# A graph and expert kernel on one core: message steps of 1024 edges with three buffers, and the steps written out on three engines

## The chip, the cores and the metric

The kernel runs on one core of a Trainium2 chip. The metric is the device time of one execution in microseconds, taken outside the profiler. Three runs of the kernel before gave 2313.3, 2310.8 and 2317.21 us, so the median is 2313.3 us. The profile is one further execution, recorded by the hardware profiler.

## The reference, cut to what matters

Four layers run over 2500 nodes of 256 features: a graph layer with attention, a layer of routed experts, a second graph layer with a dense block behind it, and a last layer of experts. There are 80,000 edges from `src` to `dst`, sorted by `dst`, and both graph layers use the same edges. What the change touches is the last part of each graph layer, the weighted sum of the source rows of all edges into one node:

```
msg = alpha[:, :, None] * h[edge_src]                      # layer 0, 4 heads of 64
agg = jax.ops.segment_sum(msg, edge_dst, num_segments=N)
...
msg = Vh[src] * a[:, :, None]                              # layer 1, 8 heads of 32
attn = jax.ops.segment_sum(msg, dst, num_segments=N)
```

## The kernel before, in words

**The edges.** A tile is 128 edges, one in each partition. There are 625 tiles. A group is GT = 4 tiles, 512 edges, and there are NG = 157 groups. The nodes lie in NT = 20 tiles of 128. Because the edges are sorted by destination, the work is a staircase: a step is one group against one node tile. Where a group holds the border between two node tiles it is gone through a second time, with the next node tile. So there are NS = 157 - 1 + 20 = 176 steps in each layer. `front` works out a table on the chip (`s.steps`: ring slot, node tile, group, and the node tile of the late addition of each step) and a second one (`s.release`: through which step a quad of tiles is used up).

**The rows.** A quad is 8 tiles, two groups. POOL fetches the source rows of a quad with eight indirect gathers (`gather_quad`, L892), one for each tile, from a table in memory into a ring of eight quads (`e_ring`). In some turns of the ring every second quad isn't gathered then: its rows were gathered in an earlier stage and stored in memory in order (`ahead`), and SP brings them into the ring with one large transfer of 1 MB (L1259). These are 20 quads of layer 0 (turns 1 to 5 of the ring) and 32 quads of layer 1 (turns 1 to 8). POOL waits for the sums of an earlier quad before it writes over its place, at most seven quads back. SP reports the quads that have landed (`rows_landed`, L1272); the last full quad is reported in two halves.

**The step (`pass_messages`, L1158 to L1369).** For step n:
- VectorE builds `pick`, a matrix of zeros and ones for each tile that says which edge goes to which node (L1333). In layer 1 it builds half of the tiles (`OURS`), and ScalarE the other half out of an absolute value and a Relu (L1288, L1297, L1305).
- ScalarE copies the weights of the group to PSUM (L1292) and in layer 1 appends eight more columns to the message (L1302).
- VectorE waits for the product of step n - LATE and adds it to the sums of its node tile (L1342). LATE is 4.
- VectorE multiplies the gathered rows by the weights, which gives `msg` (L1347).
- TensorE multiplies `pick` by `msg`, one product for each tile, summed in one PSUM bank (L1366). A product of 4-byte floats shows as two MATMUL records in the trace.

There are DEPTH = LATE + 1 = 5 buffers each of `pick`, `msg` and of the PSUM bank. In layer 1 `pick` lies in the upper half of `s.xn` (`LENT`, node tiles 10 to 19), whose content waits in memory meanwhile; SP loads the lower half back at the start of the phase (`loads`, L1250), and the upper half comes back at the start of the dense block (L2239), where TensorE reads it at L2425.

**The loops.** `staged` (L1215) writes out the first six steps and runs the other 170 as a hardware loop of 17 turns with 10 steps in each, on VectorE, ScalarE and TensorE. In the loop the step number is a register, so each wait for "n steps done" is worked out in registers and compared, and each engine loads its values from `s.steps` by a register address.

## Time and profile before

| | us |
|---|---|
| median of three runs | 2313.3 |
| lowest and highest run | 2310.8, 2317.2 |
| span of the profiled execution | 2738.8 |
| message phase of layer 0 in it | 391 to 1083 |
| message phase of layer 1 in it | 1893 to 2454 |

The profiled execution has no other time than its span, from the first to the last instruction. It is 425.5 us longer than the median. "Busy" is time in which an engine computes; register, branch and semaphore instructions are not counted. "Idle" beside a row is the time the engine stood still just before that instruction, with what ended the idle time. "issue" is idle time for which the profile shows no wait. DVE is VectorE, ACT is ScalarE, PE is TensorE and PEld its weight loads; a name with q behind it (DVEq) is the engine's sequencer, which reads the instructions and does the register work.

### The profile page before, as it was taken

Reading aid. Unit: us, or ns where it says so; the run is one execution under the profiler, and the core shown is the slowest. Engines: PE = TensorE matmul, PEld = TensorE weight load, DVE = VectorE, ACT = ScalarE, POOL = GpSimd, SP = SyncE. Lnnn points to the kernel's source line nnn. Section 1 sums busy time; section 2 is a strip of 40 time slices with the busy share of each in tenths; the row PEclk is TensorE's granted clock in tenths of the full one; section 3 lists DMA queues with packets and bytes.
Section 4 is the critical chain, followed back from the end, with each engine's and each line's share of the span. In section 5 each row is a group of like instructions: output and inputs, shape, how many; then the busy total and the mean of one; then the engine's idle time right before and its main releaser. Section 6 shows DMA issues by size and latency. Waiting matters only on the chain. (4 is left out here: it accounts for less than half of the span.)

```text
span 2738.8 us, 38544 instructions
## 1 busy us (share of the span) xinstructions
PE 1679.5 (61%) x9983; PEld 1342.2 (49%) x9983; DVE 1652.3 (60%) x2687; ACT 833.9 (30%) x2134; POOL 1444.6 (53%) x1557
## 2 busy tenths in 40 slices
PE   4367534677655544486655777504477767767688
PEld 4255423455543433486544566403355545545577
DVE  6455763677654545676424655796366657668675
ACT  3144210000000000465212222205355545534454
POOL 3655676655656664526155555477665655530050
PEclk8599857788876776588777999856689888878899
DMA  4535544555423333344152545454555555331010
GB/s 137 183 101 159 178 140 123 170 174 157 120 81 92 95 92 106 112 142 131 51 175 81 163 154 160 161 190 128 157 166 170 172 164 158 106 101 32 4 43 31
DMA packets 132988, 346.47 MB, mean 127 GB/s; under 512 B 39881, under 2 KB 66521, under 8 KB 119347
## 3 DMA queue, kind: packets, MB, share of 16 engines
q0 software_dynamic: 66144, 180.94, 23.5%
q1 hardware_dynamic: 63407, 158.51, 16.5%
q10 hardware_dynamic: 3364, 6.16, 0.7%
q8 instruction: 31, 0.51, 0.1%
q14 instruction: 42, 0.34, 0.0%
HBM read 262.24 MB, written 83.28 MB: 126 GB/s over the span
## 5 line engine op out<-in xcount | busy, mean ns | idle before, releaser
L1366 PE MATMUL ms_ps_m<-ms_msg,ms_pick 128*128 128x260 f32 x1408 | 415.6, 458 | 287.1 <-issue 199.8
L892 POOL DMA_INDIRECT e_ring<-table,e_index x465 | 442.6, 952 | 252.2 <-issue 137.6
L1347 DVE TENSOR_TENSOR ms_msg<-e_ring,ms_ps_w 128x1040 f32<-128x1040 f32 (+1 forms) x352 | 436.6, 1240 | 141.8 <-issue 128.0
L1366 PEld LDWEIGHTS ms_ps_m<-ms_msg,ms_pick 128*128 128x128 f32 x1408 | 313.0, 229 | 389.7 <-issue 332.2
L1366 PE MATMUL ms_ps_m<-ms_msg,all_xn 128*128 128x272 f32 x1408 | 386.0, 437 | 191.5 <-issue 167.1
L892 POOL DMA_INDIRECT e_ring<-table,l_index x369 | 353.9, 959 | 227.3 <-issue 111.1
L1366 PEld LDWEIGHTS ms_ps_m<-ms_msg,all_xn 128*128 128x128 f32 x1408 | 290.0, 212 | 287.3 <-issue 218.9
L767 PE MATMUL sc_ps_e<-sc_keys,sc_hot 125*128 125x100 bf16 (+1 forms) x3840 | 322.7, 241 | 168.6 <-DVE all_xn L712 141.7
L767 PEld LDWEIGHTS sc_ps_e<-sc_keys,sc_hot 125*128 125x128 bf16 x3840 | 276.8, 104 | 238.8 <-issue 123.4
L934 POOL DMA_INDIRECT w_staged<-table,l_stage_index x256 | 257.3, 1005 | 183.5 <-issue 66.9
L670 ACT ACTIVATE sc_rows<-sc_ps_b 125x512 bf16<-125x512 f32 x320 | 171.2, 598 | 433.6 <-PE sc_ps_b L755 251.8
L712 DVE TENSOR_REDUCE all_xn<-sc_ps_e 128x800 f32 (+1 forms) x240 | 234.7, 984 | 108.8 <-remote 64.2
L1292 ACT ACTIVATE ms_ps_w<-all_xn 128x16 f32 x176 | 33.0, 187 | 660.0 <-DVE ms_msg L1347 386.8
L1342 DVE TENSOR_TENSOR all_acc<-all_acc,ms_ps_m 128x260 f32 (+1 forms) x352 | 149.9, 426 | 134.0 <-issue 68.1
L1333 DVE SCALAR_TENSOR_TENSOR ms_pick<-graph_dst_col,graph_tile_base,ms_ps_lane 128x512 f32<-128x512 f32 x176 | 130.8, 743 | 134.8 <-issue 129.5
L934 POOL DMA_INDIRECT e_ring<-table,e_stage_index x160 | 159.3, 996 | 94.7 <-PE sc_ps_e L767 49.0
L707 DVE TENSOR_SCALAR sc_hot<-sc_rows,all_node_of 125x1024 bf16<-125x1024 bf16 x160 | 80.5, 504 | 140.2 <-PE sc_ps_e L767 88.9
L1333 DVE SCALAR_TENSOR_TENSOR all_xn<-graph_dst_col,graph_tile_base,ms_ps_lane 128x256 f32<-128x256 f32 x176 | 83.8, 476 | 117.5 <-issue 116.5
L755 PE MATMUL sc_ps_b<-sc_pair,sc_which 128*128 (+1 forms) x320 | 109.0, 422 | 47.9 <-DMA sc_pair<-src_pair 24.5
L1297 ACT ACTIVATE ms_gap<-graph_lane_row,ms_offset 128x128 f32<-128x128 f32 x352 | 120.4, 389 | 14.8 <-issue 11.2
L2688 POOL TENSOR_TENSOR all_xn<-all_xn,last_b 128x256 f32<-128x256 f32 x20 | 19.4, 1009 | 186.1 <-DVEq L2630 186.1
L1305 ACT ACTIVATE all_xn<-ms_gap,ms_one 128x256 f32<-128x256 f32 x176 | 89.1, 506 | 12.1 <-DMA dst_scores<-all_score 7.7
(513 smaller groups left out, 2743.3 us busy)
## 6 DMA issues: line engine op xcount, KB each, us to landing
ahead<-w_staged SPq DMA_DIRECT2D x32, 1056.0 KB
e_ring<-ahead SPq DMA_DIRECT2D x32, 1056.0 KB
ahead<-e_ring SPq DMA_DIRECT2D x20, 1040.0 KB
e_ring<-ahead SPq DMA_DIRECT2D x20, 1040.0 KB
e_ring<-table,e_index POOLq DMA_INDIRECT x465
all_acc<-ahead SPq DMA_DIRECT2D x27, 256.0 KB
ahead<-all_acc SPq DMA_DIRECT2D x27, 256.0 KB
e_ring<-table,l_index POOLq DMA_INDIRECT x369
```

Of the source, the lines that this page charges most:

```text
L670: act.activation(rows[0:KEYS, q, half * HALF:(half + 1) * HALF], ps_b[(2 * q + half) % 4][0:KEYS, :], ACT.Copy).then_inc(rows_kept, 1)
L712: dve.tensor_reduce(edge[:, bass.ds(it * ITEM + sub * SL, SL), :], found, AX.X, ALU.max).then_inc(picked, 1)
L755: pe.matmul(ps_b[(2 * i + half) % 4][:, :], which[:, :], b[:, i, half * HALF:(half + 1) * HALF], start=True, stop=True).then_inc(spread, 1)
L767: mm = pe.matmul(ps_e[lane][:, t * SLOT:t * SLOT + C], hot[0:KEYS, q % HOTS, cols], keys[0:KEYS, part, :, :].rearrange("p g h -> p (g h)") ...
L892: pool.indirect_dma_start(out=g.ring[:, slot * QUAD + i // GT, i % GT, :], out_offset=None, in_=s.table[:, :], in_offset=bass.IndirectOffs ...
L934: pool.indirect_dma_start(out=stage.rows[:, b, t, :], out_offset=None, in_=s.table[:, :], in_offset=bass.IndirectOffsetOnAxis(ap=stage.ind ...
L1297: wide = act.activation(gap[:, t - OURS, :], s.lane_row[:, :], ACT.Abs, bias=offset[:, t:t + 1])
L1305: act.activation(pick[:, b, OURS:GT, :], gap[:, :, :], ACT.Relu, scale=-1.0, bias=one[:, 0:1]).then_inc(late_pick_ready, 1)
L1333: dve.scalar_tensor_tensor(out=pick[:, b, 0:OURS, :], in0=s.dst_col[:, bass.ds(group * GT, GT)][:, 0:OURS].unsqueeze(2).broadcast_to([P, O ...
L1342: dve.tensor_tensor(into, into, ps_m[(q - LATE) % DEPTH][:, 0:W], ALU.add).then_inc(added, 1)
L1347: dve.tensor_tensor(msg[:, b, :, 0:R].rearrange("p t (h o) -> p t h o", h=H), ring[:, bass.ds(slot, 1), :, :].rearrange("p a t (h o) -> p ...
L1366: mm = pe.matmul(ps_m[b][:, 0:W], pick[:, b, t, :], msg[:, b, t, :], start=t == 0, stop=t == GT - 1)
```

## The change

Groups become 1024 edges, so that a group is a quad; the buffers of a step go from five to three, the late addition from four steps to two; and the loops of `staged` are gone on VectorE, ScalarE and TensorE. There are then 79 groups and NS = 78 + 20 = 98 steps in each layer. POOL's and SP's loops over the quads stay. The number of gathers, the ring (64 tiles) and the transfers of 1 MB stay as they are. The last full quad is no longer reported in halves. In layer 1 `s.xn` now lends 16 node tiles instead of 10, for the three picks of VectorE and the third message buffer; ScalarE's picks lie in buffers of their own and in `s.is_last`. So SP loads back 4 node tiles at the start of the phase instead of 10, and 16 instead of 10 at L2239.

```
-GT = 4
+GT = 8
-LATE = 4
-QUAD = 2
-FULL = NG // QUAD
+LATE = 2
+FULL = NG - 1
...
-LENT = slice(NT // 2, NT)
+LENT = slice(NT - 16, NT)
...
         def staged(eng, iteration, last):
 
-            unroll = COPIES * DEPTH
-            first = DEPTH + (NS - DEPTH) % unroll
-            for n in range(first):
-                iteration(n, n, n)
-            with eng.Fori(0, (NS - first) // unroll) as turn:
-                for q in range(unroll):
-                    iteration(turn * unroll + (first + q), first + q, None)
-            for n in range(NS, last):
-                iteration(n, n, n)
+            for n in range(last):
+                iteration(n)
...
+            halves = [lent[:, b * OURS * P:(b + 1) * OURS * P] for b in range(DEPTH)]
+            pick = [half.rearrange("p (t j) -> p t j", j=P) for half in halves]
+            lates, msgs = m.sb("late_pick", [P, DEPTH - 1, GT - OURS, P]), m.sb("msg", [P, DEPTH - 1, GT, W])
...
-                elif isinstance(turn, int) and (turn, slot) == LAST:
-
-                    sp.wait_ge(row_in[slot % SETS], order.before(turn, slot, True) * (16 * QUAD * GT) + 16 * GT)
-                    sp.sem_inc(rows_landed, 1)
-                    sp.wait_ge(row_in[OTHER % SETS], order.before(turn, OTHER, True) * (16 * QUAD * GT) + 16 * GT)
-                    sp.sem_inc(rows_landed, 1)
-                    return
...
-            def iteration(n, q, fixed):
-                b = q % DEPTH
+            def iteration(n):
+                b = n % DEPTH
...
                 for t in range(GT):
-                    mm = pe.matmul(ps_m[b][:, 0:W], pick[:, b, t, :], msg[:, b, t, :], start=t == 0, stop=t == GT - 1)
+                    mm = pe.matmul(ps_m[b][:, 0:W], pick[b][:, t, :] if t < OURS else late_pick[b][:, t - OURS, :], msg[b][:, t, :], start=t == 0, stop=t == GT - 1)
```

## Rows read from the trace of the kernel before

**Rows 1.** The head of the page.

```profile
span 2738.8 us, 38544 instructions
```

**Rows 2.** Windows: stretch, length, busy of PE, PEld, DVE, ACT, POOL (count), clock, DMA, GB/s.

```profile
500.00:715.00 215.00, 151.29 (x564) 113.79 (x563) 152.28 (x211) 13.12 (x70) 128.14 (x141) 0.87 0.51 162
715.00:1083.00 368.00, 207.94 (x695) 157.91 (x693) 189.13 (x259) 15.74 (x84) 229.27 (x247) 0.75 0.32 87
1990.00:2340.00 350.00, 252.75 (x947) 189.30 (x946) 232.70 (x360) 196.27 (x713) 203.35 (x225) 0.87 0.52 165
```

**Rows 3.** Groups by line, layer 0's phase, 391 to 1083: busy us, mean ns, idle.

```profile
L892 POOL DMA_INDIRECT e_ring<-table,e_index x448 | 425.3, 949 | 246.7 <-issue 132.8 <-PE ms_ps_m L1366 70.8 <-remote 43.1
L1366 PE MATMUL ms_ps_m<-ms_msg,ms_pick 128*128 128x260 f32 x1408 | 415.6, 458 | 287.1 <-issue 199.8 <-DVE ms_msg L1347 83.4
...
L1347 DVE TENSOR_TENSOR ms_msg<-e_ring,ms_ps_w 128x1040 f32<-128x1040 f32 x176 | 216.8, 1232 | 89.9 <-issue 81.5 <-remote 4.1 <-SPq L1272 3.9
L1333 DVE SCALAR_TENSOR_TENSOR ms_pick<-graph_dst_col,graph_tile_base,ms_ps_lane 128x512 f32<-128x512 f32 x175 | 130.0, 743 | 133.3 <-issue 128.0 <-SPq L1272 5.0
L1342 DVE TENSOR_TENSOR all_acc<-all_acc,ms_ps_m 128x260 f32 x175 | 73.5, 420 | 82.8 <-remote 40.9 <-issue 39.9 <-PE ms_ps_m L1366 1.5
```

**Rows 4.** Groups by line, layer 1's phase, 1893 to 2454.

```profile
L1366 PE MATMUL ms_ps_m<-ms_msg,all_xn 128*128 128x272 f32 x1408 | 386.0, 437 | 191.5 <-issue 167.1 <-ACT all_xn L1305 17.9 <-remote 6.4
L892 POOL DMA_INDIRECT e_ring<-table,l_index x339 | 321.9, 950 | 217.8 <-issue 102.4 <-PE ms_ps_m L1366 93.2 <-remote 21.9
...
L1347 DVE TENSOR_TENSOR ms_msg<-e_ring,ms_ps_w 128x1056 f32<-128x1056 f32 x176 | 219.8, 1249 | 51.8 <-issue 46.4 <-remote 4.0 <-ACT ms_ps_w L1292 1.2
L1297 ACT ACTIVATE ms_gap<-graph_lane_row,ms_offset 128x128 f32<-128x128 f32 x351 | 120.1, 389 | 14.8 <-issue 11.2 <-remote 2.5 <-ACT ms_offset L1288 1.1
...
L1333 DVE SCALAR_TENSOR_TENSOR all_xn<-graph_dst_col,graph_tile_base,ms_ps_lane 128x256 f32<-128x256 f32 x175 | 83.3, 476 | 117.5 <-issue 116.5 <-ACT ms_ps_w L1292 0.9
```

**Rows 5.** Timeline, layer 0: start us, us, instruction; the picks of two steps.

```profile
602.01 0.74 DVE L1333 SCALAR_TENSOR_TENSOR ms_pick<-graph_dst_col,graph_tile_base,ms_ps_lane 128x512 f32<-128x512 f32 x1
...
604.15 0.74 DVE L1333 SCALAR_TENSOR_TENSOR ms_pick<-graph_dst_col,graph_tile_base,ms_ps_lane 128x512 f32<-128x512 f32 x1
```

**Rows 6.** Timeline, layer 1: the picks of two steps.

```profile
2109.61 0.47 DVE L1333 SCALAR_TENSOR_TENSOR all_xn<-graph_dst_col,graph_tile_base,ms_ps_lane 128x256 f32<-128x256 f32 x1
...
2111.52 0.48 DVE L1333 SCALAR_TENSOR_TENSOR all_xn<-graph_dst_col,graph_tile_base,ms_ps_lane 128x256 f32<-128x256 f32 x1
```

**Rows 7.** Line 1347 in 850 to 856: ns min/median/max, first and last start.

```profile
L1347 DVE TENSOR_TENSOR ms_msg<-e_ring,ms_ps_w x3: 1230/1230/1230, 850.8 to 855.1; 128x1040 f32<-128x1040 f32 x3
L1347 DVEq FUSED_REGOPS  x2: 57/57/57, 851.9 to 853.4; - x2
```

**Rows 8.** Line 1347 in 856 to 881, the same columns.

```profile
L1347 DVE TENSOR_TENSOR ms_msg<-e_ring,ms_ps_w x4: 1230/1234/1237, 855.1 to 878.5; 128x1040 f32<-128x1040 f32 x4
L1347 DVEq FUSED_REGOPS  x3: 696/710/712, 856.7 to 880.6; - x3
```

**Rows 9.** DMA queues in 500 to 700: packets, MB, share of 16 engines.

```profile
q8 instruction: 1, 0.02, 0.0%
```

**Rows 10.** Timeline, the last gathers and sums of layer 1 and the dense block.

```profile
2435.15 0.95 POOL L892 DMA_INDIRECT e_ring<-table,l_index  x1 [0.99 <-PE ms_ps_m L1366]
...
2451.87 0.44 DVE L1342 TENSOR_TENSOR all_acc<-all_acc,ms_ps_m 128x272 f32 x1 [0.82 <-PE ms_ps_m L1366]
2453.70 0.44 DVE L1342 TENSOR_TENSOR all_acc<-all_acc,ms_ps_m 128x272 f32 x1 [1.40 <-PE ms_ps_m L1366]
...
2457.34 1.21 SPq L2239 DMA_DIRECT2D all_xn<-normalized  x1
...
2473.74 0.63 ACT L160 ACTIVATE dense_o_high<-w_o 128x512 fp32r<-128x512 f32 x1 [17.18 <-DMA w_bn_b<-L_gnn_bn_b]
...
2483.80 4.53 PE L2425 MATMUL dense_ps<-all_ident,all_xn 128*128 128x128 f32 x40
```

**Rows 11.** Timeline, TensorE late in layer 0: one step's eight records.

```profile
1062.51 3.83 PE L1366 MATMUL ms_ps_m<-ms_msg,ms_pick 128*128 128x260 f32 x8 [5.23 <-issue]
```

More of the change, by code:

```diff
@@ L642, in looked_up @@
             def looked_up(turn, j):
-                if isinstance(turn, int) and (turn, j) == (0, 2 * QUAD * GT):
+                if isinstance(turn, int) and (turn, j) == (0, 2 * GT):
                     pool.wait_ge(moved, 1)
                     return True
-                items = j * each // (STAGES * QUAD * GT)
-                more = j == 0 or items > (j - 1) * each // (STAGES * QUAD * GT)
+                items = j * each // (STAGES * GT)
+                more = j == 0 or items > (j - 1) * each // (STAGES * GT)
                 if isinstance(turn, int) and (turn == 0 or turn * each + items <= late):
@@ L853, in landed, with gather_quad @@
     def landed(self, pool, turn, slot):
-        pool.wait_ge(self.row_in[slot % SETS], self.order.before(turn, slot, True) * (16 * QUAD * GT))
+        pool.wait_ge(self.row_in[slot % SETS], self.order.before(turn, slot, True) * (16 * GT))
     def take_indices(self, pool, s, turn, half):
         pool.sem_inc(self.quad_begun, 1)
-        columns = SETS * QUAD * GT
+        columns = SETS * GT
         pool.tensor_copy(self.index[:, half, :], s.src_col[:, bass.ds(turn * (2 * columns) + half * columns, columns)]).then_inc(self.index_ready, 1)
-def gather_quad(pool, s, g, turn, slot, groups, free=None):
-    tiles = groups * GT if groups == QUAD else LEFT_TILES
+def gather_quad(pool, s, g, turn, slot, tiles, free=None):
     quad = turn * RQ + slot
@@ L887, in gather_quad @@
     for i in range(tiles):
-        if isinstance(turn, int) and (turn, slot) == LAST and i == GT:
-            g.landed(pool, turn, OTHER)
-        column = slot % SETS * (QUAD * GT) + i
-        group_in = g.row_in[(OTHER if isinstance(turn, int) and (turn, slot) == LAST and i >= GT else slot) % SETS]
-        pool.indirect_dma_start(out=g.ring[:, slot * QUAD + i // GT, i % GT, :], out_offset=None, in_=s.table[:, :],
-                                in_offset=bass.IndirectOffsetOnAxis(ap=g.index[:, slot // SETS, column:column + 1], axis=0)).then_inc(group_in, 16)
+        column = slot % SETS * GT + i
+        pool.indirect_dma_start(out=g.ring[:, slot, i, :], out_offset=None, in_=s.table[:, :],
+                                in_offset=bass.IndirectOffsetOnAxis(ap=g.index[:, slot // SETS, column:column + 1], axis=0)).then_inc(g.row_in[slot % SETS], 16)
 class Stage:
@@ L974, in staged_rows @@
 def staged_rows(s, width):
-    quad = P * QUAD * GT * width
-    return s.ahead[0:s.ahead.shape[0] // quad * quad].rearrange("(a p f) -> a p f", p=P, f=QUAD * GT * width)
+    quad = P * GT * width
+    return s.ahead[0:s.ahead.shape[0] // quad * quad].rearrange("(a p f) -> a p f", p=P, f=GT * width)
 def store_ahead(sp, s, stage, i, b):
-    tiles = QUAD * GT
+    tiles = GT
     sp.wait_ge(stage.staged[b], (i + (STAGES - b)) * (16 * tiles // STAGES))
@@ L1237, in lead, with gather @@
                 return max(NEARBY, FAR - (turn - (order.turns + 1)) * RQ - slot // 2)
-            def gather(turn, slot, groups):
+            def gather(turn, slot, tiles):
                 if not order.is_ahead(turn, slot):
-                    gather_quad(pool, s, g, turn, slot, groups, lambda quad: pool.wait_ge(summed, steps_through(nc, s, ENG.Pool, quad - lead(turn, slot))))
+                    gather_quad(pool, s, g, turn, slot, tiles, lambda quad: pool.wait_ge(summed, steps_through(nc, s, ENG.Pool, quad - lead(turn, slot))))
             quads(pool, gather)
@@ L1253, in _, with report @@
             lead = min(3, order.spacing - 1)
[L1255 removed]
+            def report(turn, slot, tiles):
                 if slot + lead < RQ and order.is_ahead(turn, slot + lead):
[L1257 removed]
+                    i = order.ahead_index(turn, slot + lead)
                     sp.wait_ge(msg_ready, steps_through(nc, s, ENG.SP, turn * RQ + (slot + lead) - RQ))
[L1259 removed]
+                    sp.dma_start(ring[:, slot + lead, :, :].rearrange("p t f -> p (t f)"),
                                  staged_rows(s, D + H)[bass.ds(i, 1), :, :].rearrange("a p f -> p (a f)")).then_inc(ahead_in, 16)
@@ L1299, in iteration @@
                 if TAILS:
-                    if later(fixed, DEPTH):
+                    if n >= DEPTH:
                         act.wait_ge(summed, n - (DEPTH - 1))
-                    act.activation(msg[:, b, :, R:W], most[:, bass.ds(group * GT, GT), :], ACT.Copy).then_inc(tail_ready, 1)
+                    act.activation(msg[b][:, :, R:W], most[:, bass.ds(group * GT, GT), :], ACT.Copy).then_inc(tail_ready, 1)
                 if OURS < GT:
                     act.wait_ge(gap_set, n + 1)
-                    act.activation(pick[:, b, OURS:GT, :], gap[:, :, :], ACT.Relu, scale=-1.0, bias=one[:, 0:1]).then_inc(late_pick_ready, 1)
+                    act.activation(late_pick[b], gap[:, :, :], ACT.Relu, scale=-1.0, bias=one[:, 0:1]).then_inc(late_pick_ready, 1)
             act.wait_ge(between.back_copied, backs)
@@ L2919, in graph_layers @@
                 w.w1, w.w2_low = e.sb("w1", [P, X, KB, D], side="right"), e.sb("w2_low", [P, X, KB, D], F32R, side="right")
-            staged = g.sb("staged", [P, STAGES * QUAD, GT, D + H], side="right")
+            staged = g.sb("staged", [P, STAGES, GT, D + H], side="right")
             rows[1].into(staged[:, :, :, :])
```

86 lines of the change are left out of this document (41 added, 45 removed).

## The prediction

> **What bounds the kernel now.** I read the windows first, then the groups by line of each message phase, then the timeline of a few steps and the sequencer's rows. The two message phases take 692 and 561 us of a span of 2738.8 us [rows 1, 3, 4], and the change hardly touches anything else. In neither phase is one engine busy throughout: from 500 to 715 us DVE works 152 of 215 us and PE 151, later in layer 0 POOL works 229 of 368 us [rows 2].
>
> POOL's row says what a phase can't go below. In layer 0 its 448 gathers are busy for 425.3 us with 132.8 us of short "issue" gaps between them, which is 1.246 us for each gather and 9.97 us for a quad of eight [rows 3]. The rest of its idle time is 70.8 us until TensorE has summed an older quad and 43.1 us until rows have landed. In layer 1 it is 424.3 us for 339 gathers, 1.25 us each, and 93.2 us of waits for sums [rows 4]. So POOL has 164 us of waits that quicker steps could give back, and no more: the other waits are its own.
>
> How fast are the steps when nothing disturbs them? In layer 0 they come every 2.14 us [rows 5]. Their three DVE instructions last 743 + 420 + 1232 = 2395 ns and overlap a little, so DVE sets that pace. In layer 1 they come every 1.91 us [rows 6], and at the end of the phase, where DVE only waits for TensorE, two sums are 1.83 us apart [rows 10]. DVE and TensorE are nearly level there.
>
> Between such stretches there are others in which DVE stands still with "issue" beside it: 249 us in layer 0 (81.5 + 128.0 + 39.9) and over 160 us in layer 1 [rows 3, 4]. The sequencer's row shows what these are. From 850 to 856 a register instruction of the message line lasts 57 ns and three messages are made in 6 us; from 856 to 881 the same instruction lasts 710 ns, and only four are made in 25 us [rows 7, 8]. Every register or wait instruction costs 0.7 us there, whichever it is.
>
> **Does that belong to the kernel or to its recording?** This decides most. The profiled execution is 425.5 us longer than the median. If an execution without the recorder had neither the waits for sums that these stretches cause (70.8 + 93.2) nor the gaps of 0.3 us between gathers (132.8 + 102.4), that would be 399 us less, nearly all of it. I therefore take both as the recorder's, with some doubt. The sum below is made against the profiled execution's own times, from its undisturbed stretches, and then laid on the median as a difference; for the span itself I expect another result, below.
>
> **The change part by part.** Let a pair be two quads, one gathered and one brought by the large transfer. Steps grow from 176 to 98 in a layer, and tiles gone through from 176 x 4 = 704 to 98 x 8 = 784, since the 19 border groups are now twice as large. An average pair has 4.48 steps before and 2.48 after.
>
> *Step, layer 0.* The pick grows by 512 elements. 256 elements last 476 ns and 512 last 743 [rows 3, 4], so 512 more cost 0.53 us. The message grows by 1040 elements; 1040 last 1232 ns, and the 780 elements between it and the addition's 260 (420 ns) cost 812, so 1.04 ns each and 1.08 us. The addition stays. A step is 2.14 + 0.53 + 1.08 = 3.75 us. TensorE needs 1.83 us for 272 columns, some 1.75 for 260, so 3.5 for a double step: DVE still sets the pace. A pair goes from 4.48 x 2.14 = 9.59 to 2.48 x 3.75 = 9.30 us.
>
> *Step, layer 1.* DVE: 1.91 + 0.27 + 1.10 = 3.28 us. ScalarE gets two more absolute values of some 0.34 to 0.39 us and a longer Relu, about 2.9 us in all. TensorE: 2 x 1.83 = 3.66 us. So the pace passes from DVE to TensorE, and a pair goes from 4.48 x 1.91 = 8.56 to 2.48 x 3.66 = 9.08 us. The larger border steps, not the buffers, cost that. With three buffers the message of step n waits for the sum of n - 2; after that sum DVE has the addition and the message to do, about 2.8 us, while TensorE has 3.66 us of work in step n - 1, so it isn't starved. Behind that wait on DVE the message and next pick queue, and TensorE waits for them; the margin is 0.9 us.
>
> *Where it counts.* With gathers of 0.949 us a gathered quad costs POOL 7.6 us, less than a pair of steps. Then the steps set the pace in the pairs: 20 in layer 0, 20 x (9.30 - 9.59) = -6 us, and 32 in layer 1, 32 x (9.08 - 8.56) = +17 us. The other quads are all gathered, 7.6 us each against 1.24 x 3.75 = 4.7 us of steps, and stay with POOL. With gathers of 1.246 us POOL's 9.97 us cover both, and the difference is 0. I take the first, for the reason above, and keep both ends.
>
> *Loops.* With the step number a constant, register work in the sequencer falls from roughly two steps' worth for 1024 edges to less than one. In the undisturbed stretches the sequencer runs ahead of the engine and steps follow each other without a gap, so this is costed at nothing; the cover is DVE's 2.14 us. Here the trace and a rule differ. In 200 us from 500 to 700, some seven turns of every loop, one instruction packet of 16 KB was moved on the queue that the row shows [rows 9], so the loop bodies are not fetched again. The Trainium skill, Runtime: NRT & Kernel Launch, Instruction fetch mechanics, says that "Branching breaks sequential prefetch" and that kernels prefer to be unrolled. By that rule each turn would pay a stall and writing it out would gain; I leave this to the first rival. Straight code must be fetched, some thousand instructions more; bounds: 0, as code comes in ahead of its use, to some microseconds a layer.
>
> *Ends.* After the last gather of layer 1 at 2435.2 the last sum is made at 2453.7 [rows 10]. The last steps are now double, the last full quad isn't handed over in halves, and TensorE's drain grows by 1.83 us; two late additions fewer give a little back. I take +3 us for each layer (bounds 0 and 5).
>
> *Lent tiles.* The load back at L2239 is issued at 2457.3 and its data read at 2483.8 [rows 10], 26 us later; 6 more tiles are 60% more bytes and fit. The loads queued behind it on SP's queue hold ScalarE until 2473.7, so 0 to 3 us; I take 0. SP's load at the phase's start shrinks and was hidden.
>
> **Sum:** -6 + 17 + 6 = +17 us, so 2313.3 + 17 = 2330 us.
>
> **Rival 1, faster: the slow sequencer stretches are real.** Then each DVE instruction on the queue costs 0.7 us for a good part of the phase, and halving their number for 1024 edges gives back about half of POOL's 164 us: 2313 - 80 = 2233; from -40 (2273) to all of it, -164 (2149), as the floor of POOL's row. The same price holds if a loop turn is what stalls. For it: DVE's "issue" idle time is large. Against it: the 399 of 425 us. Chance 0.28.
>
> **Rival 2, no change: POOL covers the steps.** A gather takes 1.14 us or more outside the profiler, from where POOL's quad exceeds the 9.08 us of a pair. Then only the ends are left: +6, 2319 us. Chance 0.27.
>
> **Rival 3, slower by more: TensorE's clock.** TensorE has no slack left in layer 1. Late in layer 0, after 5.2 us of standing still, one step lasts 3.83 us instead of 1.75 [rows 11]: the lower of its two levels, 1.2 GHz. A double step there lasts 7.7 us, and each wait for rows now holds back twice the work. If one in ten of the 98 steps of both layers falls to it where it is on the path, that is 20 x 2 = 40 us for half the excess: 2353 and more. Chance 0.07; the granted clock in the busy stretches is 0.87 [rows 2].
>
> My forecast has 0.38. In it the steps set the pace in the pairs.
>
> **How the numbers follow.** A measurement here can't tell less than 0.3%, 7 us, from no change. Slower by more comes from most of the forecast (0.32), rival 3 (0.07) and the upper side of rival 2 (0.05): 0.44. Same comes from the rest of rival 2 (0.18) and the lower side of the forecast (0.05): 0.23. Faster comes from rival 1 (0.28) and from a little where the doubled instructions save more than I see: 0.33. The forecast's own range is 2315 to 2345; as cases of both signs have weight, the range goes down to 2240, near rival 1's price, and up to 2348.
>
> **What would show it.** In the changed profile: 98 steps in each layer; undisturbed layer 0 messages 3.75 us apart with a message of 2.31 us and a pick of 1.28; in layer 1 3.66 us apart, with TensorE without gaps. The span itself should fall more than the time, to some 2660 us, since the recorder has fewer register instructions to slow down, and POOL's waits for sums should shrink from 164 us. If the median falls with the span, rival 1 is right and my reading of the slow stretches wrong. If layer 1's steps come faster than 3.6 us, the TensorE term is wrong. If additions wait for TensorE while it stands still, three buffers are too few.

## The result, and the profile after

| | kernel before | changed kernel |
|---|---|---|
| median, runs | 2314.9 us, 5 runs | 2334.0 us, 5 runs (2325.6 to 2342.2) |
| ratio | 1 | 1.0081, 95% interval 1.0057 to 1.0105 |
| profiled execution: its own time, span | 2738.8 us (span) | 2330.3, 2328.6 us |

The change makes the kernel slower by 19 us, 0.8%. The median lies 4 us above the forecast. But the span fell to 2328.6 us and not to some 2660, and it differs from the execution's own time by under 2 us. The profiled execution of the kernel before, on which [rows 1 to 11] rest, had been lengthened nearly everywhere, as the first experiment shows; the one of the changed kernel was not.

The groups by line of the changed kernel, layer 0's message phase, from 303 to 905 us (they answer to [rows 3]):

```profile
L884 POOL DMA_INDIRECT e_ring<-table,e_index x465 | 440.2, 947 | 141.5 <-issue 140.1 <-POOL e_index L857 0.8 <-DMA e_ring<-table,e_index 0.3
L1347 PE MATMUL ms_ps_m<-ms_msg,ms_pick 128*128 128x260 f32 x1568 | 430.1, 439 | 189.2 <-issue 146.0 <-DVE ms_msg L1328 42.8
...
L1328 DVE TENSOR_TENSOR ms_msg<-e_ring,ms_ps_w 128x2080 f32<-128x2080 f32 x98 | 227.3, 2319 | 210.8 <-SPq L1253 210.8
L1314 DVE SCALAR_TENSOR_TENSOR ms_pick<-graph_dst_col,graph_tile_base,ms_ps_lane 128x1024 f32<-128x1024 f32 x97 | 123.8, 1276 | 0.0
L1323 DVE TENSOR_TENSOR all_acc<-all_acc,ms_ps_m 128x260 f32 x98 | 41.3, 421 | 24.6 <-PE ms_ps_m L1347 24.6
```

And layer 1's, from 1555 to 2042 us (they answer to [rows 4]):

```profile
L884 POOL DMA_INDIRECT e_ring<-table,l_index x369 | 349.5, 947 | 115.9 <-issue 113.2 <-PE ms_ps_m L1347 1.5 <-POOL l_index L857 0.8
L1328 DVE TENSOR_TENSOR ms_msg<-e_ring,ms_ps_w 128x2112 f32<-128x2112 f32 x66 | 155.1, 2350 | 79.8 <-SPq L1253 79.7
```

Two things are to be seen. POOL is never idle for long: its gathers and the 0.30 us behind each of them make up the phase, 440.2 + 141.5 = 581.7 us from 303.3 to 888.5 (the rest are the copies of the indices), and 349.5 + 115.9 = 465.4 us in layer 1. Sums hold it back for 1.5 us in layer 1, where [rows 4] had 93.2, and not at all in layer 0, where [rows 3] had 70.8. The row's "issue" beside them is the 0.30 us, once for each gather. And VectorE's idle time ends at SP's line 1253, the report that rows have landed: 210.8 us in layer 0. The steps wait for rows, and rows don't wait for steps.

The steps themselves look as forecast. Undisturbed ones in layer 0, the timeline of VectorE:

```profile
560.27 2.32 DVE L1328 TENSOR_TENSOR ms_msg<-e_ring,ms_ps_w 128x2080 f32<-128x2080 f32 x1
...
564.02 2.32 DVE L1328 TENSOR_TENSOR ms_msg<-e_ring,ms_ps_w 128x2080 f32<-128x2080 f32 x1
```

and in layer 1, where each addition waits for TensorE:

```profile
1831.67 0.44 DVE L1323 TENSOR_TENSOR all_acc<-all_acc,ms_ps_m 128x272 f32 x1 [0.30 <-PE ms_ps_m L1347]
...
1835.34 0.44 DVE L1323 TENSOR_TENSOR all_acc<-all_acc,ms_ps_m 128x272 f32 x1 [0.31 <-PE ms_ps_m L1347]
```

Messages are 3.75 us apart in layer 0 (forecast 3.75), sums 3.67 us apart in layer 1 (forecast 3.66). Such stretches are short; then rows are late again.

Where do the 19 us lie, then? In the ends. The timeline of layer 1's end in the changed kernel, from the last gather on (it answers to [rows 10]):

```profile
2023.67 0.95 POOL L884 DMA_INDIRECT e_ring<-table,l_index  x1 [0.30 <-issue]
```

```profile
2025.32 2.35 DVE L1328 TENSOR_TENSOR all_xn<-e_ring,ms_ps_w 128x2112 f32<-128x2112 f32 x1 [6.63 <-SPq L1253]
...
2028.60 2.35 DVE L1328 TENSOR_TENSOR ms_msg<-e_ring,ms_ps_w 128x2112 f32<-128x2112 f32 x1
...
2033.98 0.44 DVE L1323 TENSOR_TENSOR all_acc<-all_acc,ms_ps_m 128x272 f32 x1 [2.38 <-PE ms_ps_m L1347]
2034.34 2.35 DVE L1328 TENSOR_TENSOR ms_msg<-e_ring,ms_ps_w 128x2112 f32<-128x2112 f32 x1
2037.65 0.44 DVE L1323 TENSOR_TENSOR all_acc<-all_acc,ms_ps_m 128x272 f32 x1 [0.96 <-PE ms_ps_m L1347]
2041.31 0.44 DVE L1323 TENSOR_TENSOR all_acc<-all_acc,ms_ps_m 128x272 f32 x1 [3.23 <-PE ms_ps_m L1347]
2042.07 0.24 DVE L2239 TENSOR_SCALAR dense_loop<-all_score 128x160 f32<-128x160 f32 x1 [0.32 <-PEq L2953]
```

```profile
2027.77 3.96 PE L1347 MATMUL ms_ps_m<-all_xn 128*128 128x272 f32 x8 [6.08 <-issue]
...
2033.67 2.00 PE L1347 MATMUL ms_ps_m<-ms_msg,all_xn 128*128 128x272 f32 x8
```

The last gather ends at 2024.62. Three double steps are still to come behind it, two of the last full quad and the one of the last group, which has one real tile of eight. TensorE has stood still for 6.08 us, and the first of its sums takes 5.90 us (2027.77 to 2033.67) where the next takes 3.67. The windows (stretch, length, busy times of PE, PEld, DVE, ACT and POOL, granted clock, DMA share, GB/s) show at what clock:

```profile
2026.00:2031.00 5.00, 3.23 (x7) 2.52 (x8) 5.00 (x5) 2.19 (x7) 0.00 (x0) 0.50 0.00 0
2033.00:2042.00 9.00, 8.17 (x36) 6.45 (x34) 3.58 (x4) 0.00 (x0) 0.00 (x0) 1.00 0.00 0
```

The granted clock is 0.50 during the first sum, the lower of TensorE's two levels (1.2 GHz), and 1.00 during the others (2.4 GHz). The next stage begins at 2042.07, 17.45 us after the last gather.

### The profile page after: what moved, and what is told of

It reads as the page before. It is cut to its first block and busy times, and to the rows that moved or that the text cites. A ratio compares the mean times of both kernels' runs of the same rounds, so it can differ in the third digit from the quotient of the medians.

```text
span 2328.6 us, 34451 instructions
## 1 busy us (share of the span) xinstructions
PE 1652.1 (71%) x10303; PEld 1367.6 (59%) x10303; DVE 1626.7 (70%) x2218; ACT 768.8 (33%) x1783; POOL 1459.3 (63%) x1557
## 5 line engine op out<-in xcount | busy, mean ns | idle before, releaser
L1328 DVE TENSOR_TENSOR ms_msg<-e_ring,ms_ps_w 128x2080 f32<-128x2080 f32 (+1 forms) x164 | 382.4, 2332 | 290.6 <-SPq L1253 290.5
L884 POOL DMA_INDIRECT e_ring<-table,e_index x465 | 440.2, 947 | 141.5 <-issue 140.1
L1347 PEld LDWEIGHTS ms_ps_m<-ms_msg,ms_pick 128*128 128x128 f32 x1568 | 340.7, 222 | 278.3 <-issue 215.7
L884 POOL DMA_INDIRECT e_ring<-table,l_index x369 | 349.5, 947 | 115.9 <-issue 113.2
L763 PE MATMUL sc_ps_e<-sc_keys,sc_hot 125*128 125x100 bf16 (+1 forms) x3840 | 292.1, 230 | 20.7 <-DVE all_xn L708 17.5
L708 DVE TENSOR_REDUCE all_xn<-sc_ps_e 128x800 f32 (+1 forms) x240 | 236.0, 985 | 18.3 <-PE sc_ps_e L763 12.1
L1347 PE MATMUL ms_ps_m<-ms_msg,all_xn 128*128 128x272 f32 x528 | 147.7, 427 | 73.3 <-issue 41.0
L1347 PEld LDWEIGHTS ms_ps_m<-ms_msg,all_xn 128*128 128x128 f32 x528 | 107.1, 206 | 103.5 <-issue 80.6
L1347 PE MATMUL ms_ps_m<-ms_msg,ms_late_pick 128*128 128x272 f32 x528 | 136.5, 403 | 0.0
L1314 DVE SCALAR_TENSOR_TENSOR ms_pick<-graph_dst_col,graph_tile_base,ms_ps_lane 128x1024 f32<-128x1024 f32 x98 | 125.0, 1276 | 1.1 <-issue 1.1
L1323 DVE TENSOR_TENSOR all_acc<-all_acc,ms_ps_m 128x260 f32 (+1 forms) x196 | 84.0, 429 | 59.5 <-PE ms_ps_m L1347 59.4
L1347 PEld LDWEIGHTS ms_ps_m<-ms_msg,ms_late_pick 128*128 128x128 f32 x528 | 104.5, 198 | 23.3
L1328 DVE TENSOR_TENSOR all_xn<-e_ring,ms_ps_w 128x2112 f32<-128x2112 f32 x32 | 75.2, 2350 | 44.5 <-SPq L1253 44.3
```

Of the source, the lines that this page charges most:

```text
L708: dve.tensor_reduce(edge[:, bass.ds(it * ITEM + sub * SL, SL), :], found, AX.X, ALU.max).then_inc(picked, 1)
L763: mm = pe.matmul(ps_e[lane][:, t * SLOT:t * SLOT + C], hot[0:KEYS, q % HOTS, cols], keys[0:KEYS, part, :, :].rearrange("p g h -> p (g h)") ...
L884: pool.indirect_dma_start(out=g.ring[:, slot, i, :], out_offset=None, in_=s.table[:, :], in_offset=bass.IndirectOffsetOnAxis(ap=g.index[:, ...
L1314: dve.scalar_tensor_tensor(out=pick[b], in0=s.dst_col[:, bass.ds(group * GT, GT)][:, 0:OURS].unsqueeze(2).broadcast_to([P, OURS, P]), scal ...
L1323: dve.tensor_tensor(into, into, ps_m[(n - LATE) % DEPTH][:, 0:W], ALU.add).then_inc(added, 1)
L1328: dve.tensor_tensor(msg[b][:, :, 0:R].rearrange("p t (h o) -> p t h o", h=H), ring[:, bass.ds(slot, 1), :, :].rearrange("p a t (h o) -> p ...
```

## The experiments

All are ratios to the kernel before, whose own median over these sessions was between 2312.9 and 2314.5 us. The "theory of the ends" is that POOL's gathers set the pace within both phases, so that only what follows the last gather counts.

**The kernel before, once more.** No edit.

> The kernel before once more, for a second profile of it. If the recorder lengthened the first one, its span can differ from 2738.8 us while the time stays at 2313 us. If the slow register instructions (0.7 us each) belong to the kernel, they are there again and the time without the recorder shows them too. Nothing in the computation is changed.

It took 2309.3 us with a span of 2307.5 us: this recording lengthened nothing. The groups by line of layer 0's phase, from 301 to 895 us:

```profile
L892 POOL DMA_INDIRECT e_ring<-table,e_index x465 | 440.3, 947 | 141.6 <-issue 136.5 <-PE ms_ps_m L1366 4.0 <-POOL e_index L861 0.8
...
L1347 DVE TENSOR_TENSOR ms_msg<-e_ring,ms_ps_w 128x1040 f32<-128x1040 f32 x176 | 217.4, 1235 | 214.6 <-SPq L1272 213.4 <-SPq L1268 0.6 <-SPq L1266 0.6
```

The sequencer's row of the message line in it, 790 to 881 us (it answers to [rows 8]; ns min/median/max):

```profile
L1347 DVEq FUSED_REGOPS  x22: 57/57/57, 797.3 to 879.1; - x22
```

The register instructions of 710 ns are gone, so they are no part of the kernel. The kernel before was timed 79 times beside the experiments, and no execution took longer than 2323.2 us. Whether it was the recorder that lengthened the first profiled execution to 2738.8 us, or something else that disturbed this one execution, is not shown. The 0.3 us between gathers are still there: they are the kernel's. The prediction had taken both for the recorder's, and they are different things. POOL already set the pace before the change: it waits 4.0 us for sums in this phase and 3.3 us in layer 1's, while VectorE waits over 200 us for rows. This execution is the yardstick for all that follows. From the last gather to the next stage it takes, by POOL's row in layer 0 and by POOL's and VectorE's rows in layer 1:

```profile
895.05 0.13 POOL L1486 IOTA moe_region<- 128x8 f32 x1 [8.25 <-POOLq L2972]
...
2016.04 0.95 POOL L892 DMA_INDIRECT e_ring<-table,l_index  x1 [0.30 <-issue]
```

```profile
2017.83 1.25 DVE L1347 TENSOR_TENSOR ms_msg<-e_ring,ms_ps_w 128x1056 f32<-128x1056 f32 x1 [1.15 <-SPq L1268]
...
2019.74 1.25 DVE L1347 TENSOR_TENSOR ms_msg<-e_ring,ms_ps_w 128x1056 f32<-128x1056 f32 x1
...
2024.08 0.24 DVE L2258 TENSOR_SCALAR dense_loop<-all_score 128x160 f32<-128x160 f32 x1 [0.34 <-PEq L2972]
```

8.25 us in layer 0 and 2024.08 - 2016.99 = 7.09 in layer 1. In the changed kernel POOL's row in layer 0 is:

```profile
905.17 0.13 POOL L1467 IOTA moe_region<- 128x8 f32 x1 [16.72 <-POOLq L2953]
```

So the ends grew by 8.5 and 10.4 us, 18.9 together. The gathers, from the phase's first to the end of the last, take 585 us in layer 0 in both kernels, and 467 and 469 us in layer 1. The ends come out within 1 us of each other in all profiled executions of kernels that have the same last steps. The stages between are less steady: from the end of layer 0's phase to layer 1's first gather it was 643 to 664 us, whichever the kernel. So the 18.9 us fit the 19 us between the medians, but a difference of two spans can't be accounted for to the microsecond.

In layer 0 of the kernel before, the steps are not the last to end. VectorE's last addition there ends at 893.65, and the next stage waits for POOL, whose queue closes the phase with a DRAIN instruction that lasts until 894.8 (ns min/median/max, first and last start):

```profile
L2972 POOLq DRAIN  x1: 22970/22970/22970, 871.8 to 871.8; - x1
```

That is 8.0 us behind the last gather. In the changed kernel POOL's drain ends at 896.4, again 8.0 us behind the last gather, and the steps end at 904.9.

**The steps written out, at 512 edges.** The kernel before, with the loops alone gone.

```
-            unroll = COPIES * DEPTH
-            first = DEPTH + (NS - DEPTH) % unroll
-            for n in range(first):
-                iteration(n, n, n)
-            with eng.Fori(0, (NS - first) // unroll) as turn:
-                for q in range(unroll):
-                    iteration(turn * unroll + (first + q), first + q, None)
-            for n in range(NS, last):
+            for n in range(last):
                 iteration(n, n, n)
```

> The kernel before with the steps of 512 edges written out without loops on the three engines, and nothing else. Theory of the code (straight code costs instruction fetches): +10 us or more, most of the 19. Theory of the ends (POOL's gathers set the pace everywhere, and the larger last steps of each phase cost the rest): 0, within 5 us. The Runtime page's rule that unrolling avoids stalls would make it faster than before.

2312.0 us, ratio 1.0012 (0.9996 to 1.0029). Writing the steps out neither costs nor gains anything that can be measured.

**The loops kept, at 1024 edges.** The changed kernel with 15 turns of six steps on VectorE, ScalarE and TensorE.

```
-            for n in range(last):
-                iteration(n)
+            unroll = COPIES * DEPTH
+            first = DEPTH + (NS - DEPTH) % unroll
+            for n in range(first):
+                iteration(n, n, n)
+            with eng.Fori(0, (NS - first) // unroll) as turn:
+                for q in range(unroll):
+                    iteration(turn * unroll + (first + q), first + q, None)
...
```

> The changed kernel with its loops back (15 turns of 6 steps), steps of 1024 edges and three buffers kept. Theory of the ends, and the theory that TensorE sets the pace in layer 1: as slow as the changed kernel, +15 to +20 us over before. Theory of the code: back to within 7 us of before.

2333.6 us, ratio 1.0110 (1.0086 to 1.0133): all of the loss is there with the loops kept. It belongs to the larger steps and what came with them. The instruction queues' rows of the profile's page show what code was fetched (packets, MB, share), before, and then in the changed kernel:

```profile
q8 instruction: 31, 0.51, 0.1%
q14 instruction: 42, 0.34, 0.0%
```

```profile
q8 instruction: 54, 0.88, 0.2%
q14 instruction: 66, 0.54, 0.1%
```

The straight code brings 47 packets more on the two queues, and no time that can be measured is lost with them. With 1.0012 at 512 edges, and 1.0110 looped against 1.0081 written at 1024, no gain from unrolling shows here either. In the trace of the kernel before, a turn of ten steps has 136 instructions on VectorE, 44 on ScalarE and 187 on TensorE's two queues, and from 303 to 888 us only 7 packets of code are moved, where the changed kernel has 27.

The Trainium skill, Runtime: NRT & Kernel Launch, Instruction fetch mechanics, says that "Branching breaks sequential prefetch" and that kernels prefer to be unrolled. It gives the stall to a taken branch whose target isn't in the window of two pages, which are 256 instructions each. The turns above are shorter than two pages, and the trace agrees: the loops turn without their code being fetched again.

**One product more in each step.** The changed kernel with a ninth matrix product into a bank that nobody reads.

```
                 for t in range(GT):
+                    if t == GT - 1:
+                        pe.matmul(ps_more[:, 0:W], pick[b][:, 0, :], msg[b][:, 0, :], start=True, stop=True)
```

> The changed kernel with a ninth product in each step on TensorE, into a PSUM bank that nobody reads, so the result stays the same: 0.23 us more for each of 196 steps. If the steps set the pace in the pairs of quads (my forecast), the 52 pairs of 2.48 steps cost 30 us more than the changed kernel. If POOL's gathers at 1.25 us each set it, at most the last steps show it: below 5 us more.

2333.4 us, ratio 1.0106 (1.0081 to 1.0132), against 2334.0 and 1.0081 for the changed kernel itself. Undisturbed sums in layer 1 are now 4.13 us apart and not 3.67:

```profile
1833.24 0.44 DVE L1324 TENSOR_TENSOR all_acc<-all_acc,ms_ps_m 128x272 f32 x1 [0.77 <-PE ms_ps_m L1350]
...
1837.37 0.44 DVE L1324 TENSOR_TENSOR all_acc<-all_acc,ms_ps_m 128x272 f32 x1 [0.77 <-PE ms_ps_m L1350]
```

So a product costs a step 0.46 us, twice what the expectation said, as each product is two records. By the forecast's mechanism that would have cost 32 x 2.48 x 0.46 = 37 us in the pairs of layer 1 alone. The gathers of layer 1 take 467.5 us, no more than before, and the time is where it was; only the two ends are longer, by 1.5 and 2.0 us, as no gathers cover the steps there. The forecast's mechanism, that a step of 3.66 us sets layer 1's pace, is refuted by that.

**The last quad whole, at 512 edges.** The kernel before, with the last full quad reported once.

```
-LAST = FULL // RQ, FULL % RQ - 1
+LAST = None
```

> The kernel before, except that the last full quad of each layer is reported as a whole and not in two halves, as the changed kernel has it. By the theory that the 19 us are lost in the two ends, behind the last gather: the last gathers' halves are two steps of 2.1 us later, so about 2.5 us more per layer, +5 us (2318), ratio 1.001 to 1.003, and the stretch from the last gather to the next stage grows by 2 to 3 us in each layer. By the rival that the ends are lost in the double step alone: no difference.

2323.9 us, ratio 1.0036 (1.0021 to 1.0051): 8 us, more than expected. The ends, POOL in layer 0, then POOL and VectorE in layer 1:

```profile
900.95 0.13 POOL L1486 IOTA moe_region<- 128x8 f32 x1 [11.72 <-POOLq L2972]
...
2031.80 0.94 POOL L892 DMA_INDIRECT e_ring<-table,l_index  x1 [0.30 <-issue]
```

```profile
2033.60 1.25 DVE L1347 TENSOR_TENSOR ms_msg<-e_ring,ms_ps_w 128x1056 f32<-128x1056 f32 x1 [6.13 <-SPq L1272]
...
2044.83 0.24 DVE L2258 TENSOR_SCALAR dense_loop<-all_score 128x160 f32<-128x160 f32 x1 [0.34 <-PEq L2972]
```

11.7 and 12.1 us instead of 8.25 and 7.09: 3.5 and 5.0, 8.5 us together. Four small steps instead of two are left behind the last gather, and VectorE and TensorE have stood still for 6 us first. The windows of the two ends, this kernel's and the yardstick's:

```profile
889.00:901.00 12.00, 8.68 (x32) 7.02 (x32) 9.29 (x15) 0.44 (x3) 0.28 (x2) 0.86 0.06 17
2033.00:2045.00 12.00, 8.95 (x32) 6.93 (x32) 8.79 (x15) 3.06 (x11) 0.00 (x0) 0.86 0.04 11
```

```profile
887.00:895.00 8.00, 5.05 (x21) 3.44 (x19) 4.99 (x8) 0.00 (x0) 0.00 (x0) 1.00 0.07 17
2017.00:2024.00 7.00, 6.16 (x27) 4.49 (x25) 4.82 (x8) 0.48 (x2) 0.00 (x0) 1.00 0.08 21
```

The granted clock is 1.00 in both ends of the yardstick, where the first half's steps keep TensorE busy, and 0.86 here, after the 6 us in which it did nothing. In layer 1 of the yardstick TensorE does stand still, for 4.25 us, but the steps that follow at a clock of 0.50, from 2009 to 2014, are over before the last gather ends. So the halves bring two things: less work behind the last gather, and a TensorE that is at its 2.4 GHz when it comes. How the 8.5 us divide between the two was not tested.

**A short last step, at 1024 edges.** The changed kernel, with the last step made for its one real tile.

```
+                    tiles = LEFT_TILES if n == NS - 1 else GT
...
-                for t in range(GT):
+                for t in range(tiles):
```

> The changed kernel, except that the last step makes its message and its sum for the one tile that exists and not for eight. By the theory of the ends the message falls from 2.3 us to 0.3 and the sum from 3.6 or more to 0.5, both on the last chain of each layer: 4 to 5 us less per layer, 8 to 10 less in all (2324 to 2326, ratio to the kernel before 1.005). By the rival that the 19 us are lost in the middle of the phases, in the steps: at most 2 us less.

2331.8 us, ratio 1.0060 (1.0035 to 1.0085). The other kernels with the changed kernel's steps are at 1.0081 to 1.0110; the intervals overlap. The ends are cleaner, POOL's rows:

```profile
903.82 0.13 POOL L1469 IOTA moe_region<- 128x8 f32 x1 [14.69 <-POOLq L2955]
...
2027.46 0.95 POOL L884 DMA_INDIRECT e_ring<-table,l_index  x1 [0.30 <-issue]
```

14.7 us for 16.7 in layer 0, and 15.4 for 17.45 in layer 1, where the next stage begins at 2043.85: 4.0 us less together, half of what was expected. That is read from one profiled execution of each kernel; the times are too close to show it. TensorE's rows in layer 1 show what was given back:

```profile
2031.55 3.96 PE L1349 MATMUL ms_ps_m<-all_xn 128*128 128x272 f32 x8 [6.04 <-issue]
...
2038.25 2.00 PE L1349 MATMUL ms_ps_m<-ms_msg,all_xn 128*128 128x272 f32 x8
```

The first step now takes 6.70 us (2031.55 to 2038.25) and not 5.90. The granted clock is 0.50 from 2031 to 2037 and so for nearly all of it, where in the changed kernel it was back at 1.00 before the first step was over. The shorter last step is not the reason: in the kernel with the ninth product, whose last step is no shorter, the granted clock is 0.50 from 2031 to 2036 too. What the reason is stays open. The message, 1.9 us shorter, was hidden behind the sums anyway, so that only TensorE's part of the last step came off the end. And the last two additions are now 0.9 us apart, the last one waiting for the one ahead of it and not for its sum.

**A short last step, at 512 edges.** The same edit to the kernel before.

> The kernel before, with the same edit: the last step, which has one real tile of four, made for one tile alone. By the theory of the ends 1 us of message and 1.3 us of sum fall away in each layer: 4 to 5 us less than before (2309, ratio 0.998). By the rival that DVE or the loads behind the phase set the end: no difference.

2315.3 us, ratio 0.9998 (0.9980 to 1.0015), ends of 8.25 and 6.98 us. Nothing, and the expected gain of 4 to 5 us was wrong. The trace shows two limits. VectorE's rows in layer 0:

```profile
893.01 0.42 DVE L1342 TENSOR_TENSOR all_acc<-all_acc,ms_ps_m 128x260 f32 x1 [0.44 <-PE ms_ps_m L1368]
893.87 0.42 DVE L1342 TENSOR_TENSOR all_acc<-all_acc,ms_ps_m 128x260 f32 x1 [0.44 <-DVE all_acc L1342]
```

and POOL's drain:

```profile
L2974 POOLq DRAIN  x1: 22970/22970/22970, 873.0 to 873.0; - x1
```

The last additions stay 0.87 us apart, now waiting for each other where they had waited for the last sum, so that they end only 0.5 us sooner behind the last gather (887.95): 6.3 us and not 6.85. And even that is not seen at the end, because POOL's drain lasts until 895.9, 8.0 us behind the last gather, as in the yardstick. In layer 1 it lasts until 2020.8, 6.7 us behind the last gather, and the next stage begins 0.3 us later, where the yardstick's had begun 0.4 us behind its drain.

**Three buffers, at 512 edges.**

```
-LATE = 4
+LATE = 2
```

> The kernel before with LATE at 2 instead of 4: three buffers of messages and picks and three banks, each addition two steps after its step, steps still of 512 edges in loops. By the theory that the middle of the phases goes at POOL's pace and the ends alone count: no difference, or up to 2 us less since two late additions fewer stand behind the last message of each layer. By the rival that three buffers are too few and additions wait for sums: slower by over 5 us.

2313.7 us, ratio 1.0001 (0.9988 to 1.0013). VectorE stands still for 39.2 us ahead of its additions in layer 0 and not for 1.1, but these waits only take the place of waits for rows (174.1 us instead of 214.6).

**More tiles lent out.** The kernel before, with the last 16 node tiles lent out.

```
-LENT = slice(NT // 2, NT)
+LENT = slice(NT - 16, NT)
```

> The kernel before with the last 16 node tiles lent out and loaded back instead of the last 10, as the changed kernel has it. The stage behind layer 1 was 129.6 us before and 131.7 in the changed kernel. By the theory that the larger load back costs that: +2 us. By the forecast's term: 0.

2313.4 us, ratio 1.0003 (0.9990 to 1.0016): 0, as the forecast's term had it. The stage behind layer 1, counted from its first VectorE instruction to that of the last layer, takes 131.9 us here. It takes 131.1 to 132.2 us in the six profiled kernels that report the last quad in halves, and 132.7 to 133.5 in six that don't, one of them with 10 lent tiles. So 1 to 2 us of that stage don't go with the lent tiles. They don't simply go with the halves either: the seventh kernel without halves, the one with seven gathers below, takes 131.4 us. What they go with was not tested.

**POOL's sequencer given more to do.** The changed kernel, with eight increments of an unused semaphore ahead of each gathered quad.

```
     pool.sem_inc(g.quad_begun, 1)
+    for _ in range(8):
+        pool.sem_inc(g.quad_begun, 1)
```

> The changed kernel with eight more semaphore increments on POOL in front of each gathered quad, which nobody waits for. They cost POOL's sequencer some 0.05 us each by the register instructions in calm stretches, 0.4 us a quad, and there are some 104 gathered quads in the two layers. If the gathers with their gaps set the pace: +40 us, or as many times the quad's measured growth as there are quads between the waits. If the steps set the pace in the mixed stretches, as the forecast had it: POOL's extra time is covered in the 52 pairs and only the other half counts, +20 us or less.

2339.2 us, ratio 1.0097 (1.0071 to 1.0123), within the changed kernel's own spread. The gathers' row of layer 0's phase says why it tells nothing of the pace:

```profile
L886 POOL DMA_INDIRECT e_ring<-table,e_index x465 | 440.5, 947 | 142.2 <-issue 141.9 <-DMA e_ring<-table,e_index 0.3
```

The gathers take the same time, with 142.2 us between them for 141.5. POOL's sequencer has room for eight more instructions a quad without a gather starting later, so the edit does not slow POOL and can't test who sets the pace. What lies in the 0.3 us it doesn't show.

**Seven gathers instead of eight.** The lever that does move POOL. The eighth tile of each gathered quad behind a layer's first eight is not fetched; its message is made from what the ring still holds.

```
-    for i in range(tiles):
+    for i in range(tiles if first or tiles < GT else tiles - 1):
```

> The changed kernel with seven gathers and not eight for each gathered quad behind the first eight of a layer: the eighth tile of such a quad is not fetched and its message is made from what the ring still holds. That is some 88 gathers fewer (50 in layer 0, 38 in layer 1). If the gathers set the pace at 1.25 us each: 110 us less, of which the steps take back what they need over a quad of 8.75 us, 9.30 - 8.75 in 20 pairs and 9.08 - 8.75 in 32, 21 us: -89 us, near 2245, and POOL now has waits for sums in both layers. If the steps had set the pace in the pairs, as the forecast had it, only the quads between them count, 36 x 1.25: -45 us, near 2289.

2216.0 us, ratio 0.9598 (0.9549 to 0.9647). POOL's row in layer 0, 303 to 850 us, and in layer 1, 1490 to 1950 us:

```profile
L891 POOL DMA_INDIRECT e_ring<-table,e_index x415 | 393.0, 947 | 126.4 <-issue 124.3 <-DMA e_ring<-table,e_index 0.9 <-POOL e_index L864 0.8
...
L891 POOL DMA_INDIRECT e_ring<-table,l_index x328 | 310.7, 947 | 102.1 <-issue 99.0 <-PE ms_ps_m L1355 2.7 <-DMA e_ring<-table,l_index 0.3
```

88 gathers fewer bring 118 us by the medians and 112 by the two ratios, which compare each kernel with the kernel before in its own session. In the profiled executions the gathers of the two phases together are 110 us shorter (62 and 48), 1.25 us for each gather. At 0.947 us each they could have brought 83. So the 0.3 us are paid in the timed executions too. And even with an eighth of the gathers gone POOL waits 2.7 us for sums in layer 1: the steps have not become the bound. The expectation had them take back 21 us, by holding a pair of quads against a pair's average of steps. That the ring of eight quads evens this out fits, but was only argued.

**POOL's loop written out.** The kernel before, with the loop over the gathered quads straight on POOL alone, because some gathers stand 3.3 us apart and not 1.25, once in layer 0 and twice in layer 1.

```
-            with eng.Fori(1, order.turns + 1) as turn:
+            for turn in range(1, order.turns + 1):
                 for slot in range(RQ):
                     each(turn, slot, QUAD)
```

> The kernel before with POOL's loop over the gathered quads written out as well; the steps stay in loops. The trace shows gathers that start 3.3 us after the one ahead of them and not 1.25, once in layer 0 and twice in layer 1, each 14 gathered quads apart and all inside the loop. If POOL sets the pace and these 2.05 us each are the loop's: 6 us less (2308, ratio 0.997), and the three long intervals gone. If they come from something else that straight code has too: no difference and the intervals stay. If the steps set the pace: no difference even with the intervals gone.

2312.0 us, ratio 0.9993 (0.9974 to 1.0012). The long intervals stay, at the same gathers. Layer 0's, ahead of the phase's 177th gather:

```profile
524.57 0.94 POOL L892 DMA_INDIRECT e_ring<-table,e_index  x1 [0.30 <-issue]
527.86 0.94 POOL L892 DMA_INDIRECT e_ring<-table,e_index  x1 [2.34 <-issue]
```

They are not the loop's. They go by the count of gathers and not of quads: with seven gathers a quad, where the 177th gather opens the 25th quad and not the 23rd, the long intervals are at the same gathers, the 177th of each phase and the 289th of layer 1 (starts at 527.8, 1710.6 and 1854.3). What they are stays open. None of these kernels that fetches all rows is faster than the kernel before by more than can be measured.

## Why the prediction was right in its time, and where its steps were wrong

The median, 2334.0 us, is 4 us from the forecast and in the range, and slower by more than 0.3% had the largest chance. The mechanism behind that number was wrong, though: the sum had +11 us from the middle of the phases, where the runs show next to nothing, and +6 from the ends, where they show 18.9. That the two errors made up for each other is luck.

*"Does that belong to the kernel or its recording?"* This step failed. It put the slow register instructions, the waits for sums and the gaps of 0.3 us between gathers together as the recorder's, because they added up to 399 of the 425.5 us. The yardstick's execution shows that the register instructions and nearly all of the waits (7.3 us are left of 164) belonged to the first profiled execution alone, and that the gaps are the kernel's. The two message phases last 692 and 561 us in [rows 3, 4] and 594 and 475 us in the yardstick's execution, 184 us less of the 431 us between the two spans; the other 247 us were in stages that the prediction had not looked at. It took the agreement of two sums for proof. (The 43.1 us that it read as POOL's wait for rows stand beside "remote", a release that the profile doesn't name.)

*"Where it counts", -6 and +17.* Both terms are near 0: the gathers of a phase take as long as before in layer 0 and at most 2 us longer in layer 1 (467.3 us in the changed kernel with loops). With gathers 1.25 us apart a quad costs POOL 10 us, above the 9.08 us of a pair, and this is rival 2's mechanism; a gather lies above its point of decision, 1.14 us. The ninth product (no effect in the middle) and the seven gathers (1.25 us for each that is gone) show it from both sides. The prediction had POOL's 1.246 us in its first rows and chose the other end.

*Step times.* Right: 3.75 and 3.66 us forecast, 3.75 and 3.67 measured; pick 1.28, message 2.32. They don't lie on the path while POOL gathers; they do behind the last gather.

*"Ends", +3 for each layer.* The place was right and the size was not: 8.5 and 10.4 us, beyond the bound of 5. The 18.9 us divide about so, if shares from different kernels may be added up, which no run tests:
- the last full quad not reported in halves: 8.5 us (whole_last, ends of 11.7 and 12.1 us), measured with steps of 512 edges. The prediction names that edit and gave it no price of its own.
- the empty tiles of the last step: 4.0 us (short_last_1024), measured with steps of 1024; at 512 they cost nothing.
- the rest, 6.4 us, is what remains; the double length of the two other steps fits it, but this was only argued.

Within all of them lies TensorE's clock: in layer 1 the first sum behind the wait for rows takes 5.90 us and not 3.67, 2.2 us. Rival 3 had about the right price for it, 2 us for half a double step's excess, and the wrong place.

What the step should have done is to count: how many steps are left when the last rows land, how long is each, and in what state is TensorE then? Three steps of 3.66 us, 2.1 for the clock (3.83 and not 1.75 in [rows 11]), a message of some 2.3 and the report and last addition, some 1.5 by the yardstick's rows, are 17 us. This is worked out with the result known. For layer 0 of the kernel before, the count would also have needed POOL's drain, which ends behind the steps there.

*Loops at 0, lent tiles at 0.* Both right: 1.0012 and 1.0003. The prediction held a rule on branches against its trace and left out the rule's condition. The Trainium skill, Runtime: NRT & Kernel Launch, Instruction fetch mechanics, gives the stall to a branch whose target is outside the window of two pages; these loops stay inside it, so that by this rule no turn pays a stall, and the runs agree. *Three buffers:* right that they are enough (1.0001).

*Rival 1,* that the slow sequencer stretches are real, with 0.28, is refuted by 57 ns for each of 22 instructions in the yardstick's execution, and by 1.0012 for the steps written out. *Rival 2* was nearest to what happens, and with the ends at 18.9 instead of 6 it gives 2332 us.

## What to carry to other kernels

Before rows of a trace are trusted, its span belongs beside the time of plain executions; where they differ much, find which rows are longer by comparing them with each other in calm and disturbed stretches, and don't put a regular gap that is the same in both down to the disturbance. Where one engine feeds a pipeline at a fixed pace, larger steps downstream are free in the middle and are paid at the end: count the steps left behind the last arrival, each at its full length, whether the engine has just stood still, and which other engine ends late anyway. A last piece that is handed over early, in halves, was worth 8 us here.

## What the runs showed of the hardware

- One gather of 128 rows takes 0.947 us and the next starts 0.30 us later, in both kernels and every phase of messages. Eight more sequencer instructions a quad don't change that. 88 gathers fewer take 110 us off the two phases, 1.25 us for each.
- Ahead of the 177th gather of each phase, and of the 289th in layer 1, one interval is 3.2 to 3.5 us and not 1.25 (3.9 and 4.2 in layer 1 of the changed kernel's profile), looped or written out, with eight gathers a quad or seven.
- POOL's closing drain ends 8.0 us behind the last gather in layer 0, in the kernel before and in the changed one alike, and 6.7 us behind it in layer 1. Where the steps end sooner, the next stage waits for it. (With seven gathers a quad it ends 3.6 us behind the last gather in layer 0.)
- In one recording of the kernel before, register instructions took 0.71 us and not 0.057 in some stretches, and the span was 2738.8 us; in the other the span was 2307.5.
- TensorE's granted clock was 1.00 in both ends of the yardstick. Where TensorE had stood still for 6 us just before, it was 0.86 over the end as a whole at 512 edges, and 0.50 during the first sum in the changed kernel, which then took 5.90 us and not 3.67.
